# ScalarE's gelu ahead of the signs, and the exponential's table loaded behind them

## The diff under test

On ScalarE alone, the order within a slot changes: the batch's square root (`norm_scale`) and the gelu and cast (`hidden`) now come ahead of the signs of the turned one-hots, and behind the signs of a slot that has a gelu stands a new exponential of one column, whose result nobody reads. The norms stay behind the signs, now also behind the gelu.

```diff
+        ready = sb("ready", [P, NS])
@@ (loop of ScalarE)
                 if s + 2 in FIRST and of_batch[FIRST[s + 2]] > 2:
                     norm_hi(FIRST[s + 2], 0)
+                if s + 4 in FIRST:
+                    norm_scale(FIRST[s + 4])
+                if s in UP_AT:
+                    hidden(*UP_AT[s])
                 if s + 2 < NS:
                     one_hot_turned(s + 2)
+                    if s in UP_AT:
+                        act.activation(ready[:, s:s + 1], epsc[:, :], ACT.Exp)
                 if s in K_AT:
                     keys_raw(K_AT[s])
...
                 if s in P_AT:
                     weights_hi(P_AT[s])
-                if s + 4 in FIRST:
-                    norm_scale(FIRST[s + 4])
                 if s + 3 in FIRST:
                     norms(FIRST[s + 3])
-                if s in UP_AT:
-                    hidden(*UP_AT[s])
```

## What the kernel has to compute

```python
xn = _layernorm(x)                                   # x: 6250 x 256
# graph attention: row = src, col = dst, E = 100000
Wh = xn @ W_w + W_b
e = (Wh @ a_w[:256])[col] + (Wh @ a_w[256:])[row] + a_b[0]
e = where(e > 0, e, 0.2 * e)
ex = exp(e - segment_max(e, row)[row])
att = ex / segment_sum(ex, row)[row]
h_prime = relu(segment_sum(att[:, None] * Wh[col], row))
# linear attention, 8 heads: q, k = elu + 1
x = x + h_prime + linear_attention(xn) @ Wproj.T + bproj
# mixture of experts on t = layernorm(x), 8 experts, the best 2 weighted
logits = t @ router_w.T;  combine = normalised top-2 of softmax(logits)
out = t
for e in range(8):
    h = gelu(t @ w1[e] + b1[e])
    out = out + combine[:, e:e + 1] * (h @ w2[e] + b2[e])
x = x + out
```

## The kernel as it stood

| | |
|---|---|
| time, median of 3 runs | 2280.44 us (2278.01 to 2283.45) |
| the profiled execution's own time; its span | 2278.8 us; 2277.1 us |
| TensorE busy (matmul) | 1781.7 us, 78% |
| VectorE busy | 1639.4 us, 72% |
| ScalarE busy | 940.7 us, 41% |
| GpSimd busy | 1079.7 us, 47% |
| table loads ahead of the gelu, L832 | 70, 89.8 us |
| table loads ahead of the exponentials, L735 | 61, 78.3 us |
| sign of the turned one-hots, L752 | 125 of 1.024 us; 519.5 us idle ahead of them, ended by the maxima of L1535 |
| gathers on GpSimd, L630 | 153 from 600 to 800 us; 115 from 1400 to 1600 us |

### One profiled run, no edit

How to read it: one execution, slowest core, us unless ns; L and a number is a source line. 1 busy time by engine, 2 the same in 40 slices (tenths; PEclk the granted TensorE clock), 3 DMA queues, 4 the chain that set the end, 5 groups by cost and what they waited for, 6 DMA issues and landing times.

```text
span 2277.1 us, 40519 instructions
## 1 busy us (share of the span) xinstructions
PE 1781.7 (78%) x14164; PEld 1315.6 (58%) x14164; DVE 1639.4 (72%) x4169; ACT 940.7 (41%) x2074; POOL 1079.7 (47%) x1092
## 2 busy tenths in 40 slices
PE   4788887744777857999957787778777778789998
PEld 2556574533666646777745555555555555567766
DVE  5888898954767666777867676767676768676665
ACT  5331221221333312333234555555555454566564
POOL 3000001627777777777777555555565646610000
PEclk7797987876989978999968888898999989899999
DMA  5011111115666534555444333433343348830000
GB/s 169 4 59 43 56 50 44 54 56 149 176 171 169 147 99 122 131 130 130 109 104 103 78 91 71 90 73 87 75 92 73 90 65 88 79 41 11 11 20 12
DMA packets 126402, 194.84 MB, mean 86 GB/s; under 512 B 23155, under 2 KB 93795, under 8 KB 126179
## 3 DMA queue, kind: packets, MB, share of 16 engines
q0 software_dynamic: 50176, 132.74, 27.8%
q1 hardware_dynamic: 76005, 59.35, 8.3%
HBM read 165.16 MB, written 26.68 MB: 84 GB/s over the span
## 4 chain that ended last, share of the span: by engine, by line
DVE 29%; POOL 22%; PE 20%; issue 15%; ACT 10%; DMA 2%; DVEq 1%; ACTq 0%; SPq 0%; POOLq 0%
POOL work L630 21%; PE bank L1194 5%; PE bank L1210 5%; DVE work L1731 4%; DVE big L1452 4%; ACT big L832 3%; DVE big L1718 3%; DVE mloc L1535 3%; ACT L832 3%; PE bank L925 3%; DVE big L1457 3%; DVE big L1454 2%; DVE big L1459 2%; ACT L735 2%; DVE work L1530 2%
## 5 line engine op out<-in xcount | busy, mean ns | idle before, releaser
L630 POOL DMA_INDIRECT work<-table,tiles x1000 | 1000.3, 1000 | 510.1 <-issue 287.4
L752 ACT ACTIVATE work<-bank 128x1024 f16<-128x1024 f16 x125 | 128.0, 1024 | 519.5 <-DVE mloc L1535 519.5
L1028 PE MATMUL bank<-identh,work 128*128 128x128 f16 x1000 | 98.2, 256 | 312.4 <-DVE work L1530 312.4
L1194 PE MATMUL bank<-scr,big 128*128 128x512 f16 (+1 forms) x1248 | 335.5, 428 | 2.9 <-ACT big L837 2.9
L1210 PE MATMUL bank<-big 128*128 128x256 f16 x2352 | 305.2, 273 | 0.0
L1061 PE MATMUL bank<-work,scr 128*128 128x256 f16 x1000 | 282.1, 282 | 0.0
L1060 PE MATMUL bank<-work,scr 128*128 128x257 f16 x1000 | 280.9, 281 | 0.0
L1062 PE MATMUL bank<-work,scr 128*128 128x257 f16 x1000 | 280.1, 280 | 0.0
L1028 PEld LDWEIGHTS bank<-identh,work 128*128 128x128 f16 x1000 | 72.1, 114 | 339.0 <-DVE work L1530 319.9
L1210 PEld LDWEIGHTS bank<-big 128*128 128x128 f16 x2352 | 230.1, 98 | 37.0 <-issue 0.9
L1194 PEld LDWEIGHTS bank<-scr,big 128*128 128x128 f16 x1248 | 133.0, 112 | 165.3 <-issue 85.6
(11 more groups left out here) (335 smaller groups left out, 3479.4 us busy)
## 6 DMA issues: line engine op xcount, KB each, us to landing
work<-table,tiles POOLq DMA_INDIRECT x1000
scr<-normed_cols SPq DMA_DIRECT2D x98, 128.0 KB
table<-big SPq DMA_DIRECT2D x49, 129.0 KB, 2.2
normed_rows<-scr SPq DMA_DIRECT2D x49, 128.5 KB, 2.9
big<-normed_rows SPq DMA_DIRECT2D x49, 128.5 KB
normed_cols<-big SPq DMA_DIRECT2D x49, 128.0 KB, 2.9
xs<-in_x_dram SPq DMA_DIRECT2D x4, 1536.0 KB, 14.9
out_dram<-work SPq DMA_DIRECT2D x48, 128.0 KB
```

What stands on the lines that cost most here:

```text
L630: pool.indirect_dma_start(G[:, r, j, :], None, table, bass.IndirectOffsetOnAxis(ap=col[:, t:t + 1], axis=0)).then_inc(rows_in[r // GS], 16)
L1028: mm = pe.transpose(VT[:, j * P:(j + 1) * P], V[:, j // 2, :, j % 2], identh[:, :])
L1194: mm = pe.matmul(bank[5 + f][:, 0:n * P], w1p[pw][:, e, h, f * P:(f + 1) * P], x2p[b % 2][px][:, h, 0:n * P], start=(h + m == 0), stop=(h ...
```

## Expected

The prediction took a ring of waits between VectorE, TensorE and ScalarE, with no engine full, to bound 61 shared slots; 75 us from shorter rounds plus some 20 us made about 95 us saved: 2187 us, range 2120 to 2255.

## Timing with the edit

The kernel now needs 3.5% less time.

The changed kernel takes 2199.94 us (median of four runs, 2194.53 to 2208.56), 0.9649 of the time before (95% interval 0.9616 to 0.9683), some 80 us less. The profiled execution took 2201.05 us, with a span of 2199.3 us.

What follows compares the result with a forecast made beforehand.

Steps and rivals of the forecast that it cites:

- The ring and its terms: Shared slots: waits VectorE, TensorE, VectorE, ScalarE and back bound a round, 12.6 us before, 13.0 or 10.5 us after.
- The table load: On ScalarE: the gelu's table load, 1.28 us, leaves the round for time in which ScalarE is idle.
- The clock: TensorE's up matmuls: shorter rounds leave TensorE less idle, so more take 2.8 us instead of 4.9 us.
- The rival: TensorE stays at the lower clock, every up takes 4.9 us, 0.4 us lost per slot, about 2305 us; slower: chance 0.07.
- the sum over the slots: Over 61 slots with edge and feed-forward steps: 75 us plus some 20 us more, about 95 us saved.
- The second part: Square root's table in idle time, part of VectorE's window ends and residual splits behind the up matmuls: some 20 us.
- The first part: Rounds of the 61 shared slots fall to about 11.4 us, 1.2 us saved each, 75 us in all.

## Looking back

### Why the forecast of a faster kernel was right, and its sum too large

The forecast was 2187 us, within 2120 to 2255 us; the kernel went from 2280.7 to 2199.9 us (medians of four runs each), some 80 us less where 95 were forecast. A round below is the time from one V, VectorE's product of one-hots and values, to the next; a plain round has no square root, norms, routing or closing of a window beside it; ups are the up matmuls, the experts' first product.

**The main cause** is that work of ScalarE left a ring of waits from VectorE through TensorE to ScalarE and back: the load of the gelu's table, and by the new order the square root with its own table load and the wait of gelu and cast for the maxima. In the old order ScalarE sat idle until VectorE had the maxima, then made the signs, then loaded the gelu's table. With only that load moved into the idle time, by a gelu of one column ahead of the signs, the kernel took 2227.4 us, 52 us less. With only the order changed, square root, gelu and cast ahead of the signs and the gelu's load forced back behind the up matmuls, it took 2245.8 us, 34 us less, though that run also carried 0.2 us of extra exponential in every slot. Both runs make seven table loads more than the other kernels, in the slots with the square root. With both parts it took 2199.9 us.

The mean rounds in us of the slots from 63 to 121, by what stands beside the edge step, in one trace of each kernel:

| slots | number | before | load alone | order alone | both |
|---|---|---|---|---|---|
| square root | 7 | 14.57 | 14.56 | 12.09 | 11.99 |
| norms | 7 | 16.87 | 15.44 | 16.14 | 14.40 |
| norms' statistics | 7 | 13.38 | 12.64 | 13.16 | 12.61 |
| routing | 8 | 13.25 | 12.64 | 13.62 | 12.97 |
| behind the routing | 8 | 13.08 | 12.17 | 12.52 | 12.65 |
| the others | 22 | 13.44 | 12.31 | 12.82 | 11.84 |

Of the 29 us that the order adds here to the moved load, 18 fall in the seven slots with the square root. In the other 52 it adds 11 us. By the trace of the changed kernel without its one-column exponential, which took nearly the same time, 22 of 36 us fall in the slots with the square root. No run moves the square root by itself, so what the gelu's place alone is worth stays open.

**The ring and its terms** were read rightly. The forecast had 12.6 us per round before, and after it 10.5 us with up matmuls at the higher clock or 13.0 us at the lower. The trace shows plain rounds of 10.3 us, and 13.1 to 13.2 us where up matmuls at the lower clock set them. The norms stayed on the ring as forecast: a round with them took 14.2 us, 3.9 us more than a plain one. The parts fit by themselves: 12.6 less the load of 1.28 us is 11.3 us, and with the load moved alone the plain round took 11.1 to 11.2 us; 12.6 less the 1.0 us by which ups at the higher clock end ahead of the sign's old start, with 0.2 us for the extra exponential, is 11.8 us, and with the order alone, its load behind the ups, it took 11.8 us.

**The table load** cost 1.28 us and nothing beside it. In the kernel before, the signs ended at 1547.78 us, the load ran from 1547.80 us, and the gelu began at 1549.09 us. The Trainium skill, "ScalarE: Activation LUTs", section "What ACT_TABLE_LOAD costs", gives about 1.28 us for the load, with which this agrees, and about 1.38 us for a drain beside it, 2.66 us per switch; the trace has no such gap between signs, load and gelu, and the measurement decides.

**The one-column exponential** was put at 0.2 us on the ring, with the exponential's table loaded behind the signs. The table does load there, but not because of that instruction: with it taken out the kernel took 2198.2 us, and the load still began 0.02 us behind the signs, since only the exponential itself waits for the scores. The plain round of 10.3 us is the forecast one without the 0.2 us.

**The clock** went the way that was forecast: more ups ran at the higher clock, 43 of 59 under 3 us, where it had been 22 of 59. But the reason given, that a shorter round leaves TensorE less idle, is only part of it. With the order alone plain rounds were longer, 11.8 us, and 52 of 59 ups took under 3 us; with the load alone they were 11.1 to 11.2 us, and 30 of 59 did. What goes with the clock is TensorE's idle time right ahead of the turn of V, behind which the ups stand: over the slots from 63 to 121 it was 178.8 us before, 133.3 with the load alone, 89.3 in the changed kernel and 29.5 with the order alone, where another 111.1 us of idle time lay elsewhere, ahead of the spread. In the changed kernel the 43 ups under 3 us had a median of 0.5 us of TensorE idle time ahead of the turn, the other 16 had 4.0 us. With matmuls put into that idle time in three of eight slots, the granted clock from 1400 to 1600 us went from 0.95 to 0.98 and the kernel took 2186.2 us. The Trainium skill, "TensorE: Matmul & The Clock Gate", section "What's actually happening", calls the throttled state the default one, which activity releases; the ups at a granted clock of 0.52 behind 3.99 us of idle time and at 1.00 behind none agree with it. The rival, that the clock stays low and every up costs 0.4 us, about 2305 us, did not come.

**What was mis-sized** is the sum over the slots: a mean round of 11.4 us, put at 75 us (1.2 us over 61 slots is 73), and some 20 us more for the square root and for VectorE's work hidden behind the ups. The traces show some 82 us in the shared stage, the slots that hold an edge step and a step of the experts, and some 3 us lost behind it, where little was to change. The second part is there: the slots with the square root went from a mean of 14.57 to 11.99 us, more than a plain one's 2.3 us, and the ten rounds with a window end ahead of the maxima gained 2.8 us on the mean, the other 49 1.1 us. The first part does not hold for every round, because the ring through the ups does not set every round. In slots with routing the mean round went only from 13.25 to 12.97 us, in those with the norms' statistics from 13.38 to 12.61 us. There VectorE's own order sets the time. Its timeline of a routing slot in the changed kernel:

```profile
1508.48 0.72 DVE L1533 TENSOR_TENSOR work<-work,fdp 128x1024 f16<-128x1024 f16 x1
...
1512.32 1.21 DVE L1538 TENSOR_REDUCE mloc<-bank 128x2 f32<-128x1024 f16 x1
...
1514.79 0.18 DVE L1687 TENSOR_REDUCE top<-lg 128x4 f32<-128x32 f32 x1
...
1517.48 0.19 DVE L1700 TENSOR_TENSOR one<-one 128x32 f32<-128x32 f32 x1
1518.21 0.17 DVE L1505 TENSOR_TENSOR s<-bank,work 128x8 f32<-128x8 f32 x1 [0.55 <-PE bank L1050]
```

From V (L1533) at 1508.48 us to the end of the routing (L1700) at 1517.67 us VectorE works through its own list almost without a gap, and the scores (L1505) stand behind it. Four rounds with a window end beside routing or statistics took 14.0 to 14.1 us before, in the changed kernel and with either part alone. In three of the eight slots behind the routing the ups then ran at the lower clock, 5.1 to 5.3 us; the mean round there went from 13.08 to 12.65 us. The largest single loss lies at the end, where the gathers, on which the forecast put no price, became too slow for the shorter rounds. ScalarE's waits for gathered rows in the last edge steps of the changed kernel:

```profile
1903.52 0.31 ACT L745 ACTIVATE fdp<-work,coff 128x8 f16<-128x8 f32 x1 [4.50 <-DMA work<-table,tiles]
1917.31 0.31 ACT L745 ACTIVATE fdp<-work,coff 128x8 f16<-128x8 f32 x1 [2.85 <-DMA work<-table,tiles]
1930.77 0.31 ACT L745 ACTIVATE fdp<-work,coff 128x8 f16<-128x8 f32 x1 [2.99 <-DMA work<-table,tiles]
1944.79 0.31 ACT L745 ACTIVATE fdp<-work,coff 128x8 f16<-128x8 f32 x1 [2.89 <-DMA work<-table,tiles]
```

The four rounds that end with these waits took 55.5 us; the same four took 51.1 us before, when no such wait stood there. That gives back 4.4 us, where the other 57 rounds of the stage gained some 86 us, 1.51 us each, close to the forecast's 95 us over 61. So the forecast was right on the mean of the other rounds, but by luck in part, since the kinds of slots gained from 0.3 to 2.6 us. The same kinds of slots earlier in the changed kernel took 47.2 us for four, so the waits cost some 8 us by an estimate from these means. The DMA engines are much busier here in both kernels: before, 0.44 of the time from 1750 to 1800 us and 0.89 from 1900 to 1950 us; in the changed kernel 0.42 from 1750 to 1800 us and 1.00 from 1900 to 1945 us. What makes them so is not shown.

### What to carry to other kernels

Where engines wait for each other in a ring, look for what one of them does between its release and the next one's, a table load above all, and ask whether it could run in the idle time ahead of the release; here one instruction for a load of 1.28 us was worth 52 us by itself. When a step is moved ahead of a wait, the next producer takes over the ring, with its own spread: here the up matmuls, 2.8 or 5.3 us long by TensorE's clock. And sum the gain slot by slot: rounds that another engine's own list sets gain only a part of it, and where transfers can't follow the shorter rounds some of it is given back, here 4.4 us in four rounds.

### What the runs showed of the hardware

The same twelve matmuls took 2.76 us at a granted clock of 1.00 and 5.28 us at 0.52, and 14 more matmuls in three of eight slots, about 3 us of extra work each time, made the kernel some 14 us faster, since they kept TensorE from sitting idle ahead of them.

A table load did not wait for all that its activation waits for: ahead of an exponential it began 0.02 us behind the signs while the exponential waited another 1.25 us for the scores. Ahead of the gelu it waited for one of the two semaphores that the gelu needs (the split of the slot before, 130.2 us in all), but not for the up matmuls: in one plain round it was over at 1694.65 us, and the gelu waited 0.77 us more for them.

At nearly the same rate the DMA engines were busy for very different shares of the time: in the kernel before they moved 96 GB/s at a share of 0.44 from 1750 to 1800 us, and 90 GB/s at 0.89 from 1900 to 1950 us.
